# Five groups of VectorE TENSOR_TENSORs in a graph kernel, rewritten as SCALAR_TENSOR_TENSOR with factor 1.0

## What was changed

Long TENSOR_TENSORs that read both inputs from SBUF become SCALAR_TENSOR_TENSORs that first multiply input 0 by 1.0 and then do the same operation with input 1: the low part of the edge features (L1120), the one-hot matrices of both stages (L1135, L1613), the low part of the transposed MLP rows (L1175), the weighting (L1672) and the shrinking of the node's row (L1680). The weighting's four-dimensional operand is taken apart: one instruction per head (two instructions of 128x320) in place of one of 128x640. Nothing else changes.

```diff
@@ -1117,8 +1117,8 @@
                 of = ea[0:EDIM, slot, q % 2 * UNIT * P:(q % 2 + 1) * UNIT * P]
                 if not isinstance(slot, int):
                     of = of.rearrange("p o c -> p (o c)")
-                v.tensor_tensor(ea_low[0:EDIM, q % 2, :], of, ea_high[0:EDIM, q % 2, :].bitcast(F32),
-                                ALU.subtract).then_inc(low_set, 1)
+                v.scalar_tensor_tensor(ea_low[0:EDIM, q % 2, :], of, 1.0, ea_high[0:EDIM, q % 2, :].bitcast(F32),
+                                       ALU.mult, ALU.subtract).then_inc(low_set, 1)
 
             def hid_rest(q):
                 if SPLIT_HID:
@@ -1132,10 +1132,11 @@
                 if q == 0:
                     pairs.done(rel_set, 1)
                 pairs.done(sum_mm, q - 2)
-                v.tensor_tensor(hits_r[:, q, :, :],
-                                e["iota_row"][:, :].rearrange("p (o n) -> p o n", o=1).to_broadcast([P, UNIT, P]),
-                                rel[:, UNIT * q:UNIT * q + UNIT].rearrange("p (k o) -> p k o", o=1).to_broadcast(
-                                    [P, UNIT, P]), ALU.is_equal).then_inc(hits_set, 1)
+                v.scalar_tensor_tensor(hits_r[:, q, :, :],
+                                       e["iota_row"][:, :].rearrange("p (o n) -> p o n", o=1).to_broadcast(
+                                           [P, UNIT, P]), 1.0,
+                                       rel[:, UNIT * q:UNIT * q + UNIT].rearrange("p (k o) -> p k o", o=1).to_broadcast(
+                                           [P, UNIT, P]), ALU.mult, ALU.is_equal).then_inc(hits_set, 1)
 
             def begin_block(n):
                 pairs.begin(range(-1, 5))
@@ -1172,8 +1173,8 @@
             def first_low(t, n):
                 dve.wait_ge(a1_hi[n], t + 1)
                 part = slice(KH // 2 * n, KH // 2 * (n + 1))
-                v.tensor_tensor(a1_low[:, part, :], a1T, a1_high[:, part, :].bitcast(F32),
-                                ALU.subtract).then_inc(a1_lo[n], 1)
+                v.scalar_tensor_tensor(a1_low[:, part, :], a1T, 1.0, a1_high[:, part, :].bitcast(F32),
+                                       ALU.mult, ALU.subtract).then_inc(a1_lo[n], 1)
 
             def spread(t, a, st, mv, out, aggregated):
                 for n in range(2):
@@ -1610,10 +1611,10 @@
                                                   chunk_base[:, bass.ds(chunk, 1)].to_broadcast([P, GROUP]),
                                                   ALU.subtract, ALU.subtract))
                 rounds.seen(att_mm, p - RING)
-                v.tensor_tensor(hits_r[:, slot(p), :],
-                                iota_row[:, :].rearrange("p (o n) -> p o n", o=1).to_broadcast([P, GROUP, P]),
-                                r.rearrange("p (g o) -> p g o", o=1).to_broadcast([P, GROUP, P]),
-                                ALU.is_equal).then_inc(hits_set[p % RING], 1)
+                v.scalar_tensor_tensor(hits_r[:, slot(p), :],
+                                       iota_row[:, :].rearrange("p (o n) -> p o n", o=1).to_broadcast([P, GROUP, P]),
+                                       1.0, r.rearrange("p (g o) -> p g o", o=1).to_broadcast([P, GROUP, P]),
+                                       ALU.mult, ALU.is_equal).then_inc(hits_set[p % RING], 1)
                 walk.advance()
 
             def scan(p):
@@ -1668,17 +1669,19 @@
 
             def weigh(p):
                 rounds.seen(p_set, p)
-                of = whg[:, slot(p), BY_ACT:, 0:C]
-                v.tensor_tensor(of, of, whg[:, slot(p), BY_ACT:, C:GROW].to_broadcast(
-                    [P, GROUP, HEADS - BY_ACT, C]), ALU.mult).then_inc(dve_weighed[p % RING], 1)
+                for h in range(BY_ACT, HEADS):
+                    of = whg[:, slot(p), h, 0:C]
+                    ins = v.scalar_tensor_tensor(of, of, 1.0, whg[:, slot(p), h, C:GROW].to_broadcast([P, GROUP, C]),
+                                                 ALU.mult, ALU.mult)
+                ins.then_inc(dve_weighed[p % RING], 1)
 
             def accumulate(p):
                 node = dve.snap(nodes[p % RING], min_val=0, max_val=NODE_TILES - 1)
                 rounds.seen(shrink_set, p)
                 rounds.seen(att_out, p - 1)
                 to = sum1[:, bass.ds(node, 1), :].rearrange("p a (h c) -> p (a h) c", h=HEADS)
-                chain.step(v.tensor_tensor(to, to, shrink[:, p % RING, :].rearrange(
-                    "p (h o) -> p h o", o=1).to_broadcast([P, HEADS, GROW]), ALU.mult))
+                chain.step(v.scalar_tensor_tensor(to, to, 1.0, shrink[:, p % RING, :].rearrange(
+                    "p (h o) -> p h o", o=1).to_broadcast([P, HEADS, GROW]), ALU.mult, ALU.mult))
                 rounds.seen(att_mm, p)
                 v.tensor_tensor(to, to, ps_sum[p % 2][:, :, :], ALU.add).then_inc(att_out[p % RING], 1)
 
```

## The computation

```python
# layer 0, per edge and per node
e = relu(ea @ ee_w1 + ee_b1) @ ee_w2 + ee_b2            # ea: 100000 x 64
agg = segment_sum(x[src] + e, dst)
h = (1.0 + eps) * x + agg
h = relu(_ln(h @ w1 + b1, g1, be1))                      # 256 -> 1024
h = relu(_ln(h @ w2 + b2, g2, be2))                      # 1024 -> 1024
x = _layernorm(x + relu(_ln(x + h @ w3 + b3, bn_g, bn_b)))
# layer 1, attention with 4 heads of 64
Wh = (x @ W.T).reshape(n, 4, 64)
e = leaky_relu(att_src . Wh[src] + att_dst . Wh[dst], 0.2)
e_exp = exp(e - segment_max(e, dst)[dst])
alpha = e_exp / (segment_sum(e_exp, dst)[dst] + 1e-16)
out = _layernorm(x + elu(segment_sum(alpha * Wh[src], dst)))
```

## Where the time went without the edit

| | |
|---|---|
| median of 3 runs | 3611.74 us |
| profiled execution, its own time | 3621.26 us |
| its span in the profile | 3618.9 us |
| mean granted TensorE clock, share of full | 0.947 |

### Its profile

How to read it: one execution, slowest core, us unless ns; L and a number is a source line. 1 busy time by engine, 2 the same in 40 slices (tenths; PEclk the granted TensorE clock), 3 DMA queues, 4 the chain that set the end, 5 groups by cost and what they waited for, 6 DMA issues and landing times. The chain is left out here.

```text
span 3618.9 us, 81624 instructions
## 1 busy us (share of the span) xinstructions
PE 2809.4 (78%) x16239; PEld 2348.1 (65%) x16240; DVE 2476.4 (68%) x7565; ACT 1878.5 (52%) x5859; POOL 1980.3 (55%) x1965
## 2 busy tenths in 40 slices
PE   0577889999999999999999983766677777787850
PEld 0466777777777877878787772655555565566640
DVE  7466666666666666666666654777777777777766
ACT  2233444555555555555555542666666666666643
POOL 3677655444443433333333324777777777777752
PEclk9999999999999999999999995999999999989885
DMA  8999977766666655555555552333333333343433
GB/s 281 249 259 245 220 190 185 178 165 160 159 154 152 154 137 141 132 136 130 131 138 130 132 102 73 101 100 99 99 101 103 101 103 102 102 105 103 106 97 122
DMA packets 392307, 513.29 MB, mean 142 GB/s; under 512 B 141126, under 2 KB 207436, under 8 KB 392268
## 3 DMA queue, kind: packets, MB, share of 16 engines
q0 software_dynamic: 183168, 377.48, 41.6%
q1 hardware_dynamic: 177996, 106.55, 11.8%
q10 hardware_dynamic: 31104, 28.83, 2.6%
HBM read 478.59 MB, written 34.05 MB: 142 GB/s over the span
## 5 line engine op out<-in xcount | busy, mean ns | idle before, releaser
L706 POOL DMA_INDIRECT xg<-x_parts,idx x952 | 931.0, 978 | 1130.8 <-DMA idx<-in_srcT 885.7
L1414 POOL DMA_INDIRECT sums<-wh_table,gidx x960 | 984.2, 1025 | 306.2 <-issue 285.5
L1562 PE MATMUL ps_att<-sums,hits_r 128*128 128x260 f32 x1870 | 511.8, 407 | 0.0
L1456 ACT ACTIVATE sums<-sums 128x64 f32<-128x64 f32 x1880 | 487.9, 337 | 6.1
L1127 DVE SCALAR_TENSOR_TENSOR hid_low<-ps_hid,hid_high 128x512 fp32r<-128x512 f32 x461 | 316.3, 686 | 194.8 <-ACT hid_high L934 193.2
L934 ACT ACTIVATE hid_high<-ps_hid 128x512 fp32r<-128x512 f32 x461 | 273.0, 592 | 281.5 <-PE ps_hid L740 279.5
L738 PE MATMUL ps_hid<-ee_whl,ea_high 128*128 128x256 f32 x922 | 269.0, 313 | 145.1 <-DVE ea_low L1120 103.6
L1562 PEld LDWEIGHTS ps_att<-sums,hits_r 128*128 128x128 f32 x1870 | 353.1, 205 | 41.3
L754 PE MATMUL ps_sum<-xg,edge_hits 128*128 x920 | 285.8, 311 | 110.1 <-DVE edge_hits L1135 101.4
L800 PE MATMUL ps_w<-w_high,a_high 128*128 128x512 f32 x784 | 332.4, 424 | 1.3 <-DVE a_low L1175 0.8
L802 PE MATMUL ps_w<-w_high,a_low 128*128 128x512 f32 x784 | 310.1, 396 | 0.0
(11 more groups left out here) (222 smaller groups left out, 6671.8 us busy)
## 6 DMA issues: line engine op xcount, KB each, us to landing
ea<-in_eaT SPq DMA_DIRECT2D x476, 128.0 KB
sums<-wh_table,gidx POOLq DMA_INDIRECT x960
xg<-x_parts,idx POOLq DMA_INDIRECT x952, 3.5
arena<-in_x ACTq DMA_DIRECT2D x98, 128.0 KB, 2.1
wh_table<-arena ACTq DMA_DIRECT2D x49, 130.0 KB, 2.2
staged<-in_x SPq DMA_DIRECT2D x7, 896.0 KB, 11.2
x_parts<-x_high SPq DMA_DIRECT2D x7, 896.0 KB, 9.0
x_rows<-arena ACTq DMA_DIRECT2D x49, 128.0 KB, 3.4
```

The source lines that it names most:

```text
L706: g.indirect_dma_start(xg[:, BLOCK * u + k, :], None, e["x_parts"].bitcast(F32R), bass.IndirectOffsetOnAxis(ap=idx[u][:, k:k + 1], axis=0) ...
L1414: g.indirect_dma_start(rows_by_slot[:, GROUP * u + k, :], None, e["table"], bass.IndirectOffsetOnAxis(ap=idx[u][:, k:k + 1], axis=0)).then ...
L1456: ins = a.activation(row[:, 0:C], row[:, 0:C], ACT.Copy, scale=row[:, C:GROW])
L1562: mm = t.matmul(ps_sum[p % 2][:, :, :], hits[:, at, :], whg[:, at, :, :], start=(k == 0), stop=(k == GROUP - 1))
```

## Forecast, written ahead of the run

The prediction took GpSimd's gathers to bound the attention. Nothing from the merged loop or the kind of instruction, and 8 us (of a computed 15) from splitting the weighting, gave 3603 us, range 3583 to 3622.

## On the chip

About level: a run takes 0.41% less time than it did.

The kernel after took 3594.57 us (median of 6 runs, 3588.05 to 3601.24), the kernel before 3610.43 us (median of 6, 3602.84 to 3612.97): 15.9 us less, a ratio of 0.9959 with a 95% interval of 0.9947 to 0.9972.

What follows compares the result with a forecast made beforehand.

Steps and rivals of the forecast that it cites:

- The kind of instruction does not matter: Attention gathers: SCALAR_TENSOR_TENSOR holds GpSimd like TENSOR_TENSOR, so most of about 75 us of gather stretching would not come back.
- The merged loop would not move: Merged loop: TensorE is the limit (1577 of 1750 us busy), VectorE instructions get no longer (425 against 427 ns); nothing expected.
- VectorE has the slack for the split: Attention weighting: two instructions cost VectorE about 0.09 us more per group, 16 us over 188 groups, covered by its slack.
- The prediction's way to a slower kernel: Attention: VectorE's extra 0.09 us delays the freed slot and shifts gathers under the one-hot line, giving 3624 us; chance of slower 0.20.
- 15 us for a shorter hold under evenly spread starts: Attention weighting: a waiting gather enters between the two halves; with gather starts spread evenly, less stretching is worth 15 us.
- The halving: Attention weighting: 8 us taken instead of 15, because gather starts relative to VectorE are not even.
- the prediction's own example: Attention gather at 2666.08 under the one-hot line: took 1.52 us, its excess of 0.57 claimed to be what was left.
- its 0.21 and 0.13 us per group: Attention weighting: computed gather stretch per group, 0.21 us with one whole instruction, 0.13 us with two halves.

## Review

### Why the prediction was right, and where its sum was off

**The main cause.** The attention is bound by GpSimd, which issues gathers of 128 rows back to back. A gather that begins while VectorE runs a long instruction with both inputs in SBUF is held until about the end of that instruction. The change cut one such instruction, the weighting, from one of 128x640 (821 ns) into two of 128x320 (485 ns each); a waiting gather now gets in between the two, and the longest gather under the weighting took 1.28 us instead of 1.58. With this split alone, and every instruction still a TENSOR_TENSOR, the kernel took 3593.88 us against 3610.7 of the kernel before (ratio 0.9940, 0.9925 to 0.9956), the same as the whole change (3594.57 against 3610.43, ratio 0.9959, 0.9947 to 0.9972). With the kind of instruction changed everywhere but in the weighting, and the weighting left whole, it took 3607.64 us (0.9990, 0.9977 to 1.0002).

**The kind of instruction does not matter: right.** The prediction took from one SCALAR_TENSOR_TENSOR of the merged loop, under which a gather took 1.05 instead of 0.94 us, that this kind holds GpSimd just as a TENSOR_TENSOR does. In the kernel after, SCALAR_TENSOR_TENSORs of 128x640 stretched 91 gathers by 29.3 us, in the run with the weighting left whole 101 gathers by 34.5 us. The durations are equal too (827 ns before and after). The Trainium skill, page "SBUF — State Buffer", section "Who interferes with whom", says that a VectorE instruction with two SBUF inputs contends with a GpSimd instruction that reads SBUF; its section "Summary: rules for kernel authors" adds that the second to issue fully blocks until the first finishes. The trace of before agrees where VectorE came first: a gather that began 0.12 us into an instruction of 0.82 us lost 0.57 us. It does not where the gather came first: in the kernel after, a 128x640 instruction that began 0.05 us behind a gather of 0.95 us took 0.82 us, where the mean of its kind is 827 ns. The section "Who interferes with whom" also tells of a probe in which `tensor_tensor` was not seen to stall DMA, and infers that descriptor generation needs only the write side. For these indirect gathers the measurement decides: a TENSOR_TENSOR did stall them, by up to 0.65 us (1.59 against 0.94).

**The merged loop would not move: right as far as measured.** The rewritten lines there kept their durations (420 and 420 ns, 413 and 412 ns, 692 and 693 ns). The attention behind the loop began at 2222.1 and 2222.5 us in the two kernels with the rewritten lines; with the old lines it began at 2227.2 us in the kernel before and at 2217.9 to 2219.9 in the three other runs, so what differs there is no more than executions of the old lines differ. With every kind changed but the weighting's, and no split, no gain stood clear of the interval (0.9990, 0.9977 to 1.0002).

**VectorE has the slack for the split: right, and nearly used up.** The prediction put the second instruction at 0.09 us per group. It measured 0.07: the two halves take 0.89 us, the whole took 0.82. In the attention (2230 to 3510 us) GpSimd waited 12.0 us for the lists of a freed slot instead of 6.7. The next step of the same kind cost more: with the one-hot matrices split as well, gather stretching fell from 50.4 us in the kernel after to 33.6, but the idle time between gathers rose by 19.0 us, that wait for the lists reached 26.9 us, and the kernel took 3596.92 us, no less than with one split. At that point the wait for the freed ring slot, which comes behind VectorE and TensorE, gives back what GpSimd gains. The prediction's way to a slower kernel, extra time on the loop back to the freed slot, can be seen in these waits, but at 0.07 us a group it cost little.

**The size: within the range, but too small.** The prediction worked out 15 us for a shorter hold under evenly spread starts, then took about half, 8 us, because the starts are not even. The measured gain is 15.9 us. The halving had no number behind it, and it is the term that was mis-sized: under the weighting itself the stretching fell by 11.1 us (28.9 to 17.8).

The sum behind the 15 us was off as well. It took the excess of a gather for all that was left of VectorE's instruction; in the prediction's own example 0.70 us were left, and the gather lost 0.57. So its 0.21 and 0.13 us per group, 39 and 24 us over 188 groups, are both too high, and only their difference comes near the measured one.

That the total came near the 15 us before the halving, and stayed in the range, is in part luck. Two terms that the sum left out added to it (a shift under the one-hot line was named only as a way to a slower kernel): the stretching fell by 9.2 us under the one-hot line (38.5 to 29.3) and by 6.1 us under the shrinking of the row (8.8 to 2.7), two lines whose durations did not change. All gathers together took 26.6 us less, and the idle time between them took back 5.1 us: that is the 21.5 us by which the attention was shorter in the two traces (1276.4 to 1254.9 us), more than the 15.9 us of the medians. The two terms are a matter of where in VectorE's group the gathers begin. It is not shown that they belong to the split: with the split alone they stood at 32.6 and 2.5 us, but in the run with a memset of 112 ns behind the unsplit weighting they stood at 31.1 and 4.2, in an execution 8.8 us below that kernel's median. By its median that kernel took 3607.7 us (0.9989, 0.9977 to 1.0000), so a longer group by itself does not bring the gain. How much of the two terms comes with the shorter hold, with the 70 ns or with the execution that was profiled stays open.

### What to carry to other kernels

Where GpSimd's gathers bound a stage, look at what VectorE runs in the first tenth of a microsecond of each stretched gather. Here it was an instruction with two SBUF inputs of 128x256 to 128x640, and a gather that began under one lost what was left of it less 0.12 us. A long one therefore both catches more gathers and costs each of them more: in the kernel before, two of 0.82 us cost 38.5 and 28.9 us over the stage, one of 0.43 us cost 8.8. Cut the longest ones in two, one at a time, as long as VectorE keeps slack in its own loop; the second cut here already gave back what it gained. Writing TENSOR_TENSOR as SCALAR_TENSOR_TENSOR with factor 1.0 changed neither the duration nor the hold.

### What the runs showed of the hardware that was not expected

Only the beginning of a gather was held. In the kernel after, timeline, start us, duration us:

```profile
2397.95 0.82 DVE L1614 SCALAR_TENSOR_TENSOR hits_r<-iota_row,sums 128x640 fp32r<-128x640 f32 x1
2398.69 0.89 DVE L1674 SCALAR_TENSOR_TENSOR sums<-sums 128x320 f32<-128x320 f32 x2
...
2397.90 0.95 POOL L1415 DMA_INDIRECT sums<-wh_table,gidx  x1 [0.30 <-issue]
2399.15 1.25 POOL L1415 DMA_INDIRECT sums<-wh_table,gidx  x1 [0.30 <-issue]
```

The gather at 2397.90 began 0.05 us ahead of the one-hot line, ran beside all of it and took 0.95 us. Another, at 3043.39, began 0.10 us behind such a line and took 1.55. Between the two lies a sharp edge: in the kernel before no gather was held that began up to 0.04 us behind the start of one of the three long lines, and the earliest one that was held began 0.05 us behind it. How long the gather is held follows as sharply: over its 271 stretched gathers the excess is what was left of the instruction less 0.11 to 0.13 us.

VectorE, in turn, was hardly held: its 128x640 one-hot line took between 824 and 899 ns in the kernel before, 827 in the mean. Beside each of the four that took 845 ns or more a gather had its start within 0.04 us of the line's own, and took 0.95 us.

TensorE's granted clock in the attention fell a little as the stage got shorter, from 0.94 (2230 to 3400 us) before to 0.92 in the same stretch after; its busy time there rose from 866.55 to 906.89 us for 5022 and 5138 matmuls. TensorE does not bound this stage, and the stage got shorter all the same.
